# Attention scores with one packed copy of the keys: each head's matmul on its own 32 rows of the array

## What was changed

The keys are kept once, `kT`, packed by heads as the queries are. A score matmul takes only the 32 rows of its head from both operands. The memset of the zeros goes, and a turned chunk of keys is copied out of PSUM by one instruction over 128 partitions instead of four over 32. The mask matmul on the diagonal is unchanged.

```diff
--- before.py
+++ after.py
@@ -273,7 +273,7 @@
         qg = sba("qg", [P, T, G, R])
         kg = sba("kg", [P, T, G, R])
         vg = sba("vg", [P, T, G, R])
-        kz = sba("kz", [P, G, S], F32R)
+        kT = sba("kT", [P, S], F32R)
         qT = [sba(f"qT{n}", [P, W], F32R) for n in range(2)]
         qmT = [sba(f"qmT{n}", [P, W], F32R) for n in range(3)]
         probs = [sba(f"probs{n}", [P, G, W]) for n in range(NPS)]
@@ -429,7 +429,6 @@
             pool.wait_ge(var_ready, 1)
             pool.tensor_tensor(rstd1[:], var1[:], mhalf[:], ALU.pow).then_inc(pow_done, 1)
             pool.tensor_tensor(rstd[:], var[:], mhalf[:], ALU.pow).then_inc(pow_done, 1)
-            pool.memset(kz[:].bitcast(F32), 0.0).then_inc(consts, 1)
 
             def power(s, first):
 
@@ -471,7 +470,7 @@
                         pool.affine_select(out=edge, in_=edge, compare_op=ALU.is_ge, fill=0.0, base=0,
                                            pattern=[[0, G], [1, P]], channel_multiplier=-1).then_inc(masked, 1)
 
-            pool.wait_ge(consts, 14)
+            pool.wait_ge(consts, 13)
             pool.wait_ge(ld_c, 16 * 4)
             pre = [x for x in tally(PRE) if x[0][0] in "kqv"]
             for c in range(NS):
@@ -594,9 +593,7 @@
                         act.wait_ge(at_full, count(n, "turn"))
                         if kind == "K":
                             c = args[0]
-                            for h in range(G):
-                                rows = slice(h * R, (h + 1) * R)
-                                last = act.activation(kz[rows, h, c * W:(c + 1) * W], tp[rows, :], ACT.Copy)
+                            last = act.activation(kT[:, c * W:(c + 1) * W], tp, ACT.Copy)
                         else:
                             last = act.activation(queries(kind, args[0])[:], tp, ACT.Copy)
                         last.then_inc(at_free, 1)
@@ -764,10 +761,7 @@
                     if on_vector(kind, args):
                         c = args[0]
                         v.wait_ge(at_full, count(n, "turn"))
-                        for h in range(G):
-                            rows = slice(h * R, (h + 1) * R)
-                            last = v.tensor_copy(kz[rows, h, c * W:(c + 1) * W], tp[rows, :])
-                        last.then_inc(at_free, 1)
+                        v.tensor_copy(kT[:, c * W:(c + 1) * W], tp).then_inc(at_free, 1)
                     if kind == "M":
                         s = args[0]
                         v.wait_ge(mx_free, count(n, "U", 1))
@@ -1003,13 +997,14 @@
                         earlier = 0 if items is pre else PRE_N["U"]
                         if n["U"] + earlier > BEFORE[m]:
                             pe.wait_ge(mx_free, (g * NE) * G + (earlier + n["U"] + 1 - BEFORE[m]))
-                        q = qT[s % 2][:, i * P:(i + 1) * P]
+                        rows = slice(h * R, (h + 1) * R)
+                        q = qT[s % 2][rows, i * P:(i + 1) * P]
                         bank = smax[BANK[m]]
                         if c < s:
-                            pe.matmul(bank, q, kz[:, h, c * W:(c + 1) * W], start=True, stop=True).then_inc(mx_full, 1)
+                            pe.matmul(bank, q, kT[rows, c * W:(c + 1) * W], start=True, stop=True).then_inc(mx_full, 1)
                         else:
                             wide = (i + 1) * P
-                            pe.matmul(bank[:, 0:wide], q, kz[:, h, c * W:c * W + wide], start=True, stop=False)
+                            pe.matmul(bank[:, 0:wide], q, kT[rows, c * W:c * W + wide], start=True, stop=False)
                             pe.matmul(bank[:, wide - P:wide], identb[:], maskb[:], start=False, stop=True).then_inc(mx_full, 1)
                     if kind == "S":
                         s, b, h = args
@@ -1019,7 +1014,8 @@
                             pe.wait_ge(at_free, count(n, "turn", 1))
                         if n["S"] > BEFORE[k] or items is not pre:
                             pe.wait_ge(exp_done, count(n, "S", -BEFORE[k]))
-                        pe.matmul(sT[BANK[k]][:, 0:W - off], kz[:, h, b * P:(b + 1) * P], qmT[QM[s]][:, off:W],
+                        rows = slice(h * R, (h + 1) * R)
+                        pe.matmul(sT[BANK[k]][:, 0:W - off], kT[rows, b * P:(b + 1) * P], qmT[QM[s]][rows, off:W],
                                   start=True, stop=True).then_inc(st_full, 1)
                     if kind == "X":
                         values(args[0], grp)
```

## The computation

```python
def _L0_attn_ref(x, ln1_g, ln1_b, Wqkv, bqkv, Wo, bo, ln2_g, ln2_b, W1, b1, W2, b2):
    H, hd = (NUM_HEADS, HEAD_DIM)                 # 16, 8
    normed = _layer_norm(x, ln1_g, ln1_b)         # x: (1, 2048, 128)
    qkv = (normed @ Wqkv + bqkv).reshape(B, S, 3, H, hd)
    qkv = jnp.transpose(qkv, (2, 0, 3, 1, 4))
    q, k, v = (qkv[0], qkv[1], qkv[2])
    q = q * cos + _rotate_half(q) * sin
    k = k * cos + _rotate_half(k) * sin
    scores = jnp.einsum('bhqd,bhkd->bhqk', q, k) / math.sqrt(hd)
    scores = jnp.where(causal[None, None], -jnp.inf, scores)
    attn = jax.nn.softmax(scores, axis=-1)
    attn_out = jnp.einsum('bhqk,bhkd->bhqd', attn, v)
...
```

## Baseline

| | |
|---|---|
| median of 3 runs | 932.66 us (930.5 to 934.59) |
| span of the profiled execution | 931.5 us |
| PE busy | 853.5 us (92%) |
| DVE busy | 655.7 us (70%) |
| ACT busy | 544.5 us (58%) |
| POOL busy | 206.7 us (22%) |
| chain that ended last | PE 77%, DVE 10%, issue 6%, ACT 4% |

### Profiler output for the unedited kernel

One profiled execution on the slowest core, in us unless ns is written; L12 is line 12 of the kernel. 1 busy time (PEld: TensorE's weight loads), 2 busy tenths in 40 slices (PEclk: granted clock), 3 DMA queues, 4 the chain that ended last, 5 costly groups with the idle time before them and its releaser, 6 DMA issues.

```text
span 931.5 us, 15983 instructions
## 1 busy us (share of the span) xinstructions
PE 853.5 (92%) x4432; PEld 514.4 (55%) x4432; DVE 655.7 (70%) x1268; ACT 544.5 (58%) x1071; POOL 206.7 (22%) x291
## 2 busy tenths in 40 slices
PE   2658999999999999999999999888699999999997
PEld 1335555455555455454555554356577677676675
DVE  2999887387785577683778872146877777777776
ACT  2302766766576767576667668633355555655653
POOL 7362020102111001201010101176702212112112
PEclk9769999999999999999999999979599999999999
DMA  4000000000000000000000000032000000000001
GB/s 98 1 0 1 1 1 2 1 1 2 3 2 1 1 1 1 4 1 1 2 1 1 1 1 1 1 117 70 23 1 1 0 0 0 0 0 0 0 0 45
DMA packets 15048, 9.06 MB, mean 10 GB/s; under 512 B 4128, under 2 KB 14848, under 8 KB 14976
## 3 DMA queue, kind: packets, MB, share of 16 engines
q1 hardware_dynamic: 12768, 7.39, 2.9%
q10 hardware_dynamic: 2208, 0.80, 0.4%
HBM read 7.14 MB, written 1.05 MB: 9 GB/s over the span
## 4 chain that ended last, share of the span: by engine, by line
PE 77%; DVE 10%; issue 6%; ACT 4%; POOL 1%; DMA 1%; DVEq 1%; SPq 0%; ACTq 0%; POOLq 0%
PE ps L1022 15%; PE ps L970 14%; PE ps L1009 9%; PE ps L1135 8%; PE ps L1012 6%; PE ps L1104 5%; PE ps L1106 5%; PE ps L1105 5%; DVE mpart L762 3%; PE ps L996 3%; PE ps L1013 2%; PE ps L1062 2%; ACT probs L610 2%; PE ps L1125 2%; ACT kz L599 1%
## 5 line engine op out<-in xcount | busy, mean ns | idle before, releaser
L762 DVE TENSOR_REDUCE mpart<-ps 128x1 f32<-128x512 f32 (+3 forms) x640 | 355.1, 605 | 84.5 <-PE ps L1009 43.1
L610 ACT ACTIVATE probs<-ps 128x512 f32<-128x512 f32 (+3 forms) x640 | 302.3, 542 | 146.0 <-PE ps L1022 144.4
L1022 PE MATMUL ps<-qmT,kz 128*128 128x512 f32 (+3 forms) x640 | 245.2, 408 | 15.0 <-ACT probs L610 7.8
L1022 PEld LDWEIGHTS ps<-qmT,kz 128*128 128x128 f32 x640 | 118.3, 191 | 86.0 <-ACT probs L610 69.4
L1009 PE MATMUL ps<-kz,qT 128*128 128x512 f32 x384 | 161.8, 426 | 2.2 <-DVE mpart L762 0.7
L970 PE MATMUL ps<-probs,vg 128*32 128x512 f32 (+3 forms) x1280 | 149.9, 541 | 1.3 <-ACT probs L610 1.1
L471 POOL TENSOR_SCALAR_AFFINE_SELECT probs<-probs 128x512 f32<-128x512 f32 x64 | 40.6, 635 | 351.0 <-ACT probs L610 351.0
L1009 PEld LDWEIGHTS ps<-kz,qT 128*128 128x128 f32 x384 | 72.1, 188 | 70.1 <-DVE mpart L762 60.2
L900 DVE TENSOR_TENSOR h_lo<-hexp,h_hi 128x512 fp32r<-128x512 f32 (+1 forms) x108 | 89.1, 828 | 26.5 <-ACT h_hi L639 26.5
L651 ACT ACTIVATE gate<-ps 128x512 f32<-128x512 f32 (+1 forms) x108 | 63.8, 594 | 61.1 <-PE ps L1106 61.1
L917 DVE TENSOR_TENSOR hexp<-gate,ps 128x512 f32<-128x512 f32 (+1 forms) x108 | 74.2, 687 | 34.9 <-PE ps L1106 20.2
(11 more groups left out here) (141 smaller groups left out, 885.3 us busy)
## 6 DMA issues: line engine op xcount, KB each, us to landing
wgu<-in_L_ffn_Wg SPq DMA_DIRECT2D x9, 176.0 KB, 2.3
wgu<-in_L_ffn_Wu SPq DMA_DIRECT2D x9, 176.0 KB, 2.5
wdn<-in_L_ffn_Wd SPq DMA_DIRECT2D x9, 128.0 KB, 2.5
x_in<-in_L_attn_x SPq DMA_DIRECT2D x4, 256.0 KB, 4.4
out<-attn SPq DMA_DIRECT2D x4, 256.0 KB, 2.5
w_sb<-in_L_attn_W ACTq DMA_DIRECT2D x2, 256.0 KB, 4.9
wdn<-in_L_ffn_Wd SPq DMA_DIRECT2D x9, 48.0 KB, 2.6
wqkv_sb<-in_L_attn_Wqkv ACTq DMA_DIRECT2D x1, 192.0 KB, 3.4
```

Of the source, the lines that this page charges most:

```text
L610: act.activation(probs[k % NPS][:, h, off:W], sT[BANK[k * G + h]][:, 0:W - off], ACT.Exp, scale=SCALE).then_inc(exp_done, 1)
L762: v.tensor_reduce(out=mpart[s % 2][:, i, h, c:c + 1], in_=smax[BANK[MAXIMA.index(args)]][:, 0:width], axis=AX, op=ALU.max).then_inc(mx_fre ...
L1022: pe.matmul(sT[BANK[k]][:, 0:W - off], kz[:, h, b * P:(b + 1) * P], qmT[QM[s]][:, off:W], start=True, stop=True).then_inc(st_full, 1)
```

## On the chip

The edit cost 23.6% of the run time.

The changed kernel took 1157.47 us against 933.62 us, ratio 1.2365 (95% interval 1.2301 to 1.2428). The ratio compares the undisturbed runs alone; one of the changed kernel's four, at 1167.82 us, was a slower one and counts only in its median. Its profiled execution took 1156.15 us, with a span of 1154.2 us.

The account below looks back on a forecast made before the run. The prediction took TensorE as the limit in the attention (about 91 to 597 us) and VectorE's maxima ahead of it. Overlap -75, mask switches +40 and copies -10 summed to -45 us, giving 888 us, range 835 to 955.

Parts of the forecast that it names:

- way to slower: Attention: row groups don't overlap, each mask-matmul switch costs twice 0.19 us, 1010 us; cheaper switch 960 us; chance of slower 0.23.
- VectorE's maxima as the limit: Ahead of 91 us: VectorE's maxima bound the kernel there, so the change wins nothing.
- 75 us from overlapping row groups: Attention behind 91 us: neighbouring heads' score matmuls overlap on different rows, saving 75 us, 30% of 250, mostly in narrow steps.
- The switches: Diagonal mask matmuls (L1013), 128 rows between two of 32: about 230 at something like 0.19 us each give back 40 us.
- The copies: Turned keys: one copy instead of four takes ScalarE from 28.2 us to 7; some 10 us on the chain are saved.

## Looking back

### Why the prediction was wrong

**The main cause: the granted clock.** With score matmuls on 32 of the 128 rows TensorE ran most of the attention at 1.2 GHz instead of 2.4 GHz. The mean granted clock over the attention was 0.99 before (100 to 590 us) and 0.58 after (110 to 820 us). Laid beside the kernel before by the 640 exponentials, 208 of the 222.7 us that the span grew lie in half-clock stretches of the attention, and 12 more in the maxima ahead of it, at a clock of 0.50. That the rows do it is shown by four runs. With the same packed keys but all 128 rows in each score matmul, the clock was 0.97 over the run and the time 917.67 us. With 64 rows it was 0.813, with 32 rows 0.694, at the same switches between array shapes, so it isn't the switching. With 32 rows and the 256 mask matmuls left out it was 0.705, so it isn't those either. With all score matmuls on the same 32 rows it was 0.632, though they streamed one behind another and TensorE stood idle for only 3.6 of 924 us, so it is neither the overlap nor idle time.

Two lines of the chain, the same eight values matmuls of 512 columns that the diff doesn't touch (start us, us, what): the kernel before at full clock, and the changed one at half clock.

```profile
188.71 0.99 PE ps L970 x8
```

```profile
272.96 1.87 PE ps L964 x8
```

This is how such a cause is recognised: an instruction that nothing was done to has become 1.9 times as long, while the instructions of VectorE and ScalarE kept their lengths (606 against 605 ns, 536 against 542).

The Trainium skill, "TensorE: Matmul & The Clock Gate", Part 1, says that the clock is set by how busy the engine has been. A profile's busy share is no measure of that here: TensorE was busy in 97% of the attention of both kernels. The runs show besides that a 32-row matmul holds the clock less well than a 128-row one of the same width.

**The step that failed first.** The prediction took every duration from a trace in which the clock was full (0.24 us for a score matmul, 1.00 us for a values step) and never asked whether the change would alter the clock. Its way to slower, serial row groups with dear switches at 960 to 1010 us, lacked it as well, so even the range of 835 to 955 us was too low. Ahead of 91 us it had VectorE's maxima as the limit, so that nothing changes there; at a clock of 0.50 TensorE became the limit, and the first exponential came 12 us later.

**The second step that failed: 75 us from overlapping row groups.** The prediction let 30% of 250 us of score matmuls go (the chain of the kernel before held 276 us of them between the first and the last exponential). The row groups do overlap, and well where nothing holds them back. The changed kernel in order of time, at full clock (start us, us of the instruction, engine, line, what):

```profile
155.34 0.49 PE L1004 MATMUL ps<-kT,qT 32*128 32x512 f32 x1
155.35 0.50 PE L1018 MATMUL ps<-qmT,kT 32*128 32x512 f32 x1
155.35 0.50 PE L1004 MATMUL ps<-kT,qT 32*128 32x512 f32 x1
155.36 0.48 PE L1018 MATMUL ps<-qmT,kT 32*128 32x512 f32 x1
```

Four start within 0.02 us, on four different row groups, and hold the chain for 0.44 us, against 4 x 0.23 in the kernel before: 2.1 times the speed. That is rare. Another stretch at full clock:

```profile
181.74 0.49 PE L1018 MATMUL ps<-qmT,kT 32*128 32x512 f32 x1
181.75 0.50 PE L1004 MATMUL ps<-kT,qT 32*128 32x512 f32 x1
181.75 0.50 PE L1018 MATMUL ps<-qmT,kT 32*128 32x512 f32 x1
182.07 0.41 PE L1004 MATMUL ps<-kT,qT 32*128 32x512 f32 x1
182.09 0.49 PE L1018 MATMUL ps<-qmT,kT 32*128 32x512 f32 x1
182.59 0.50 PE L1004 MATMUL ps<-kT,qT 32*128 32x512 f32 x1
183.02 1.07 PE L964 MATMUL ps<-probs,vg 128*32 128x512 f32 x8
```

Three start together. The fourth and the sixth are matmuls of the maxima that wait for VectorE to read their PSUM bank (its maxima end at 181.94 and 182.54 us), and the sixth stands alone and holds the array for 0.43 us up to the values matmuls, as long as the four above. Six take 1.28 us, or 0.21 each. Of the 259 score matmuls that ran at full clock, 137 had no other that began within 0.04 us.

What the overlap gains at full clock is taken back elsewhere. In the full-clock stretches of the attention the chain of the changed kernel holds the score matmuls for 46% of the time (53% in the kernel before at full clock), but the mask matmuls for 9% (3%) and VectorE's maxima for 12% (1%). Over the 513 us of attention that is, as an estimate from these shares, some 35 us less for the score matmuls where the prediction had 75, some 35 us more for the mask matmuls, and VectorE as the limit for most of the rest. So full clock alone would not have made the change worth 75 us: those stretches did the work of 107 us in 109 us. In the run with 480 full-row matmuls added, the full-clock stretches, less the added matmuls, did the work of 328 us in 322 us. A reservation: full-clock stretches aren't a random sample of the work.

The Trainium skill, "TensorE: Matmul & The Clock Gate", Part 3, gives 3.07 times the speed for four row groups of 512 columns. The four together above came to 2.1 times, and in the kernel as a whole the alternation with other shapes and the waits for PSUM banks use the gain up.

**The switches: right in kind and about right in size.** The prediction took 0.19 us for each of 230 mask matmuls, 40 us. The chain of the changed kernel on the diagonal at full clock (start us, us, what):

```profile
188.13 0.31 PE ps L1007
188.44 0.16 PE ps L1008
188.60 0.31 PE ps L1007
188.91 0.16 PE ps L1008
```

In the kernel before, for a wider maxima matmul, of 384 columns, and its mask:

```profile
184.43 0.18 PE ps L1012
184.61 0.07 PE ps L1013
```

A 256-column maxima matmul with its mask holds the chain for 0.47 us, where one of 384 columns held it for 0.25 us. So the switches cost at least 0.22 us there. With the mask matmuls left out the changed kernel took 1062.36 instead of 1157.47 us, 0.37 us for each, mostly at half clock and with the mask matmul's own time in it. "TensorEngine Tiling (Array Packing)" of the Trainium skill, Key Properties, says that changing the tiling mode drains the engine; the 0.16 us of a mask matmul between 32-row ones, against 0.07 us between 128-row ones, agree.

**The copies: right, and larger than said.** With the keys packed and the matmuls left on 128 rows the kernel took 917.67 us against 935.12 us, 17 us less where 10 had been taken. ScalarE's copies of keys fell from 28.2 us (48 of 588 ns) to 7.2 us (12 of 599 ns). The prediction left out VectorE's copies of keys: the chain of the kernel before held ScalarE's for 2.1% and VectorE's for 1.3% of the attention (90 to 603 us), 17 us together, and the chain of the run with packed keys and 128 rows holds neither.

### What to carry to other kernels

Before narrowing matmuls to fewer rows, ask what the granted clock will do: with all 128 rows in each score matmul, zeros included, this kernel ran its attention at full clock (0.99), and with 32 rows mostly at half. After such a change look at the clock first, and at the length of an instruction that wasn't touched. Row groups pay where several matmuls on different groups stand next to each other, with no other array shape and no wait for a PSUM bank between them: one that stood alone between two shapes took 0.43 us at full clock, four together 0.44 us.

### What the runs showed of the hardware that was not expected

- The granted clock went with the rows of the score matmuls, at an unchanged number, width and order: 0.97 with 128 rows, 0.813 with 64 (keys kept twice), 0.694 with 32, 0.632 with 32 and no overlap. The profile shows TensorE 92 to 96% busy in all four.
- The clock has just two levels in these traces, and with 32 rows it moves between them all through the attention: 109 us at full and 614 us at half clock. 480 added matmuls over 128 rows took that to 414 and 378 us.
- Overlap of row groups pays at half clock, in this kernel: at 32 rows the attention took 723 us with overlap and 924 us with all score matmuls on the same rows; at half clock alone, 1.51 and 1.83 times as long as the same work in the kernel before.
- Four 512-column score matmuls on four row groups went through in 0.44 us at full clock, and one alone took 0.43 us.
